# A graph layer's node stage: square root, reciprocal and shift for two groups at once, and the result one step later

### What is the reference?

```python
sc = ...            # x0 @ Wsc0 and x1 with Wsc1, both times a
e0, e1 = f0[edge_src], f1[edge_src]
mid0 = w0 * e0 * sh0
mid1 = w3 * einsum(e1, sh1) / sqrt(3)
mid2, mid3 = w1 * e0 * sh1, w2 * e1 * sh0
# smean: segment_sum(v, edge_dst) / clip(count, 1)
alpha = scal @ Wa * a * inv96
conv = concatenate([scal @ Wl2_s, vec with Wl2_v], axis=1) * a * inv96
y = x + sc + alpha * conv
out = (y - mean(y)) / sqrt(var(y) + 1e-5)      # over the 160 columns
```

### Which lines change?

Square root, reciprocal and shift are made in even steps only, for the two groups that lie five and six behind. fin of a group, until now five steps behind, is written six steps behind. The copy of the transposed x, 512 columns and 128 columns apart so far, is one operation on 640 columns. The waits that count these semaphores follow; no buffer's size and nothing of GpSimd's or TensorE's program is changed.

```diff
--- before.py
+++ after.py
@@ -341,6 +341,14 @@
 
             return RING * i + (b - behind + 1)
 
+        def both(b):
+
+            return slice((b - 6) % RING, (b - 6) % RING + 2)
+
+        def twos(i, b, behind):
+
+            return (RING * i + b - behind) // 2 + 1
+
         def side(h):
             return slice(h * HALF, h * HALF + WP)
 
@@ -774,25 +782,24 @@
 
             def step(i, b):
                 b0, b1 = b % 2, (b - 1) % 2
-                if group_alive(i, b, 5):
-                    past = (b - 5) % RING
+                if b % 2 == 0 and group_alive(i, b, 5):
+                    two = both(b)
 
                     act.wait_ge(stats_ready, groups(i, b, 5))
                     if group_has(i, b, 5 + RING):
-                        act.wait_ge(rstd_ready, groups(i, b, 5 + RING))
+                        act.wait_ge(rstd_ready, twos(i, b, 6 + RING))
                     else:
                         act.wait_ge(table_ready, 1)
-                    nc.scalar.activation(std[:, past], stats[:, past, :, 2], ACT.Sqrt,
+                    nc.scalar.activation(std[:, two], stats[:, two, :, 2], ACT.Sqrt,
                                          scale=1.0 / D, bias=eps[:, 0:1]).then_inc(std_ready, 1)
                 if group_alive(i, b, 0):
 
                     act.wait_ge(xt_ready, groups(i, b))
                     if group_has(i, b, 2):
                         act.wait_ge(sc_ready, groups(i, b, 2))
-                    nc.scalar.activation(xt[:, b0, 0:GROUP].rearrange("p k e -> p (k e)"),
-                                         ps[:, 0, :], ACT.Copy)
-                    nc.scalar.activation(xt[:, b0, GROUP], xt_ps[:, GROUP, :], ACT.Copy
-                                         ).then_inc(xt_out, 1)
+                    nc.scalar.activation(xt[:, b0].rearrange("p k e -> p (k e)"),
+                                         xt_ps[:, 0:GROUP + 1, :].rearrange("p k e -> p (k e)"),
+                                         ACT.Copy).then_inc(xt_out, 1)
                 if group_alive(i, b, 2):
 
                     act.wait_ge(coef_ready, groups(i, b, 2))
@@ -802,11 +809,13 @@
                         last = nc.scalar.activation(agg[:, b0, k, :], agg_ps[b0][:, k, 1:1 + D],
                                                     ACT.Copy, scale=coef[:, b0, k:k + 1])
                     last.then_inc(agg_ready, 1)
-                if group_alive(i, b, 5):
-
-                    act.wait_ge(shift_ready, groups(i, b, 5))
-                    if past % 2 == 0 and group_has(i, b, 5 + RING):
-                        act.wait_ge(stored[past // 2], 16 * (i + (b - 5 - past) // RING))
+                if group_alive(i, b, 6):
+                    past = (b - 6) % RING
+
+                    if past % 2 == 0:
+                        act.wait_ge(shift_ready, twos(i, b, 6))
+                    if past % 2 == 0 and group_has(i, b, 6 + RING):
+                        act.wait_ge(stored[past // 2], 16 * (i + (b - 6 - past) // RING))
                     for k in range(GROUP):
                         last = nc.scalar.activation(fin[:, past, k, :], res[:, past, k, :],
                                                     ACT.Identity, bias=shift[:, past, k:k + 1],
@@ -1030,7 +1039,8 @@
                     res[:, b, 2 * c:2 * c + 2, :].rearrange("p k w -> p w k"))
 
             def step(i, b):
-                b0, past = b % 2, (b - 5) % RING
+                b0 = b % 2
+                two = both(b) if b % 2 == 0 else None
                 if group_alive(i, b, 2):
                     nodes = (RING * i + b - 2) % X_RING
                     g = groups(i, b, 2)
@@ -1054,7 +1064,7 @@
 
                     dve.wait_ge(res_ready, groups(i, b, 4))
                     if group_has(i, b, 4 + RING):
-                        dve.wait_ge(shift_ready, groups(i, b, 4 + RING))
+                        dve.wait_ge(shift_ready, twos(i, b, 4 + RING))
                     take_stats(b, 0)
                 if group_alive(i, b, 2):
                     dve.wait_ge(rcnt_ready, g)
@@ -1066,12 +1076,12 @@
                     dve.wait_ge(ra_ready, g)
                     nc.vector.tensor_tensor(agg_ps[b0][:, :, GRA], agg_ps[b0][:, :, GATE],
                                             ra[:, b0], ALU.mult).then_inc(gra_ready, 1)
-                if group_alive(i, b, 5):
-
-                    dve.wait_ge(std_ready, groups(i, b, 5))
+                if b % 2 == 0 and group_alive(i, b, 5):
+
+                    dve.wait_ge(std_ready, twos(i, b, 6))
                     if group_has(i, b, 5 + RING):
                         dve.wait_ge(fin_ready, groups(i, b, 5 + RING))
-                    nc.vector.reciprocal(rstd[:, past], std[:, past]).then_inc(rstd_ready, 1)
+                    nc.vector.reciprocal(rstd[:, two], std[:, two]).then_inc(rstd_ready, 1)
                 if group_alive(i, b, 2):
                     dve.wait_ge(gra_ready, g)
                     nc.vector.tensor_tensor(coef[:, b0], agg_ps[b0][:, :, GRA], ra[:, b0],
@@ -1086,12 +1096,12 @@
                         column[:].unsqueeze(1).broadcast_to([P, 2 * WC_ROWS, P]),
                         lab[:, b0].rearrange("p k c -> p (k c)").unsqueeze(2)
                         .broadcast_to([P, 2 * WC_ROWS, P]), ALU.is_equal).then_inc(hot_ready, 1)
-                if group_alive(i, b, 5):
-
-                    dve.wait_ge(rstd_ready, groups(i, b, 5))
+                if b % 2 == 0 and group_alive(i, b, 5):
+
+                    dve.wait_ge(rstd_ready, twos(i, b, 6))
                     nc.vector.scalar_tensor_tensor(
-                        out=shift[:, past], in0=stats[:, past, :, 1], scalar=-1.0,
-                        in1=rstd[:, past], op0=ALU.mult, op1=ALU.mult
+                        out=shift[:, two], in0=stats[:, two, :, 1], scalar=-1.0,
+                        in1=rstd[:, two], op0=ALU.mult, op1=ALU.mult
                     ).then_inc(shift_ready, 1)
 
             node_steps(dve, step)
```

### What does the profiler show before the change?

One profiled execution on the slowest core, in us unless ns is written; L12 is line 12 of the kernel. 1 busy time (PEld: TensorE's weight loads), 2 busy tenths in 40 slices (PEclk: granted clock), 3 DMA queues, 4 the chain that ended last, 5 costly groups with the idle time before them and its releaser, 6 DMA issues.

```text
span 1050.2 us, 29299 instructions
## 1 busy us (share of the span) xinstructions
PE 991.4 (94%) x8726; PEld 940.1 (90%) x8726; DVE 907.7 (86%) x3171; ACT 649.1 (62%) x1865; POOL 742.8 (71%) x907
## 2 busy tenths in 40 slices
PE   4869999999999999999999998999999999999993
PEld 3869999999999999999999997988989888898883
DVE  4858888888888888888888886899999999999995
ACT  1324444444444444444444443799999999999997
POOL 6736666666666656666666662898988998899983
PEclk9979999999999999999999998999999999999997
DMA  4743433334333433343333434799999999999992
GB/s 142 191 150 107 114 110 106 105 106 119 106 106 107 117 103 110 105 117 108 106 106 115 109 105 128 210 276 285 290 291 287 291 295 286 297 291 294 302 289 109
DMA packets 86808, 183.57 MB, mean 175 GB/s; under 512 B 17438, under 2 KB 47930, under 8 KB 86651
## 3 DMA queue, kind: packets, MB, share of 16 engines
q1 hardware_dynamic: 67707, 149.09, 45.7%
q0 software_dynamic: 18944, 32.60, 14.8%
HBM read 116.68 MB, written 64.95 MB: 173 GB/s over the span
## 4 chain that ended last, share of the span: by engine, by line
PE 74%; POOL 11%; issue 10%; DMA 2%; DVE 2%; ACT 1%; SPq 0%; POOLq 0%; ACTq 0%; DVEq 0%
PE ps L659 16%; PE ps L672 11%; PE ps L718 9%; PE ps L649 8%; PE ps L728 5%; POOL xa L591 4%; PE ps L667 4%; PE ps L647 4%; PE ps L638 4%; PE ps L632 4%; PE ps L669 3%; PE ps L707 3%; POOL xa L587 2%; PE ps L629 2%; POOL res L610 2%
## 5 line engine op out<-in xcount | busy, mean ns | idle before, releaser
L550 POOL DMA_INDIRECT gat<-table,src_now x392 | 373.4, 953 | 221.6 <-issue 107.5
L771 ACT ACTIVATE z<-ps 128x130 f32<-128x130 f32 x196 | 55.2, 282 | 286.7 <-PE ps L672 283.1
L659 PEld LDWEIGHTS ps<-h_sb,wt 128*128 128x128 f32 x1568 | 209.4, 194 | 10.6
L659 PE MATMUL ps<-h_sb,wt 128*128 128x128 f32 x1568 | 209.9, 278 | 0.0
L718 PE MATMUL ps<-win,hot 60*128 60x162 f32 x2352 | 190.4, 307 | 1.6 <-ACT agg L802 0.2
L718 PEld LDWEIGHTS ps<-win,hot 60*128 60x128 f32 x2352 | 167.0, 187 | 19.1 <-issue 10.9
L811 ACT ACTIVATE fin<-res,shift,rstd 128x160 f32<-128x160 f32 x392 | 172.1, 511 | 13.2 <-DVE shift L1092 12.2
L610 POOL TENSOR_TENSOR res<-agg,pre 128x640 f32<-128x640 f32 x98 | 151.6, 1547 | 14.0 <-ACT agg L802 12.2
L672 PE MATMUL ps<-wy,mid 128*128 128x161 f32 x784 | 151.3, 316 | 0.0
L1084 DVE TENSOR_TENSOR hot<-column,lab 128x768 f32<-128x768 f32 x98 | 144.4, 1474 | 0.5 <-issue 0.5
L909 DVE SCALAR_TENSOR_TENSOR msg<-ps,sha,z 128x161 f32<-128x161 f32 x392 | 132.9, 381 | 0.6 <-issue 0.6
(11 more groups left out here) (99 smaller groups left out, 1855.1 us busy)
## 6 DMA issues: line engine op xcount, KB each, us to landing
win<-rows SPq DMA_DIRECT2D x392, 114.6 KB, 4.7
rows<-msg SPq DMA_DIRECT2D x98, 326.0 KB
xin<-x_g SPq DMA_DIRECT2D x98, 322.0 KB, 6.3
out<-fin SPq DMA_DIRECT2D x49, 640.0 KB, 7.1
gat<-table,src_now POOLq DMA_INDIRECT x392, 2.7
eas<-ea_t SPq DMA_DIRECT2D x5, 512.0 KB
wt<-weights SPq DMA_DIRECT2D x1, 945.5 KB, 4.7
shs<-sh_t SPq DMA_DIRECT2D x1, 752.0 KB
```

Source lines behind the costliest of these rows:

```text
L550: pool.indirect_dma_start(out=gat[:, n, 0:XW], out_offset=None, in_=table, in_offset=bass.IndirectOffsetOnAxis(ap=src_now[:, n:n + 1], axis=0)
L659: last = nc.tensor.matmul(w_ps[:, c, :], wt[:, w:w + P], h_sb[:, b1, :], start=True, stop=True)
```

### What were the times without the change?

| | |
|---|---|
| median of three runs | 1055.94 us (1054.18 to 1056.84) |
| the profiled execution | 1051.91 us, span 1050.2 us |
| TensorE matmul busy over the span | 94% |
| VectorE busy | 86% |
| GpSimd busy | 71% |
| ScalarE busy | 62% |
| node stage, 780 to 860 us: TensorE, VectorE, ScalarE, GpSimd busy | 77.11, 74.18, 75.15, 71.65 of 80 us |
| the same stretch: DMA share, granted clock | 1.01, 1.00 |

### What did the forecast say?

A closed three-step loop through fin and res was to bound the node stage: 4.13 us a step, 0.31 us more, 29 us over 93 steps, plus about 1.5 us at the end, less a few: 1084 us, range 1064 to 1098.

### What happened to the run time?

Change in run time: +4.3%.

The changed kernel takes 1099.09 us (median of 10 runs, 1096.18 to 1102.66) against 1053.43 us of the kernel before in the same measurement: ratio 1.0434, 95% interval 1.0409 to 1.0459, some 46 us more. The forecast was slower, 1084 us, range 1064 to 1098.

A forecast was written before the change was run, and what follows sets the result against it.

The forecast's parts named there:

- The closed loop: Node stage: res starts behind fin, closing a three-step loop through xa, transposes, matmuls, pre, shift or agg, back to fin.
- The length of the loop: Node stage: 3 x 3.82 + 1.1 = 12.55 us, less small deductions some 12.4 us, 4.13 us a step.
- collide less in a longer step: VectorE and GpSimd in the node stage: fewer collisions may give back a few us.
- The old step: Node stage before the change: (868.41 - 860.77) / 2 = 3.82 us a step, some 93 full steps.
- The delay that fin gives to the transposes: TensorE's transposes: res starts 1.75 us later, slack is 0.67 us, so they come about 1.1 us later.
- The saved work: Halved square roots and merged copy: about 0.15 us a step saved on ScalarE and 0.1 us on VectorE.
- The other side: Node stage: loop closes within the old step, VectorE's 0.1 us counts in each, 1048 us; chance of faster 0.07.
- The end: After the last full steps: the last two fins in a row add about 1.5 us.

### Why the direction was right and the size was not

**The cause.** The changed kernel is slower because fin, the normalized result, is written one step later, while two places that wait for it stayed where they were: GpSimd before it overwrites a slot of res (the sum that fin is made from, in a ring of four slots), and SyncE before its store. With both given their old distance (five slots for res, the store a step later) and all the rest of the change kept, the kernel took 1052.56 us, level with the kernel before (ratio 0.9984, 0.9958 to 1.0011). With five slots for res alone it took 1070.66 us, with the later store alone 1098.73 us, against 1099.09 us of the change as it was made. So GpSimd's wait is the main part, some 28 of the 46 us, and SyncE's wait is the rest, which comes back only once the first is gone. The reverse holds too: the old kernel with one slot less for res, which brings fin a step nearer to GpSimd, went from 1055 to 1122.11 us.

**The closed loop: right.** The prediction said that res would begin behind fin instead of behind agg, and that fin, res, xa, transposes, matmuls, pre, agg or shift and fin would close a loop over three steps. The timeline shows it: fin ends at 863.39 us, res begins at 863.56, and TensorE waits for xa. With a fifth slot for res the loop is open, and the step falls from 4.36 to 4.10 us.

**The length of the loop: mis-sized, because two engines collide more and not less.** The prediction put the loop at 12.4 us for three steps, 4.13 us a step, and said that VectorE and GpSimd would collide less in a longer step and give back a few us. That is the step that failed. The loop took 4.36 us a step, 13.1 us for three, and the term that grew is GpSimd's small multiply for xa, 128 columns that the transposes need: 0.41 us in the old timeline, 1.11 in the new one (means over 160 us: 0.53 and 1.10). The 0.70 us stand on the loop; over three steps they are 0.23 us a step, as much as the gap between 4.13 and 4.36. In the old kernel the one-hot operation, VectorE's comparison with two SBUF inputs, mostly met GpSimd's operation on the labels (454 ns in the mean), which held up little: res began 0.08 us after agg, the scaled aggregate that it also waits for, had ended. Pushed back by fin, res now ends while the one-hot operation is in progress, and the multiply behind res pays; the labels' operation is back at 191 ns. With the one-hot operation replaced by one that has a single SBUF input, the multiply took 0.405 us, the step 4.11 us and the kernel 1074.9 us. So 24 of the 46 us went with that operation. Two things are in them. One is the multiply, by the sum above an estimated 0.23 x 93 = 21 us. The other is VectorE's shorter operation (0.95 instead of 1.41 us), which lets shift, the last input of fin, come earlier: fin's wait for shift fell from 13.4 to 0.9 us in 320 us. No run divides the 24 us between the two.

**Smaller sizes in the sum, and some luck.** The old step was read off two shifts as 3.82 us; over 320 us it is 3.90. Against 3.90, a step of 4.13 us is 0.23 us more, over 93 steps 21 us and not 29. That the forecast of 1084 us stood no farther from the measured 1099.09 is luck: its own loop, taken against 3.90 us, would have put it some 8 us lower. The delay that fin gives to the transposes was put at 1.1 us. By the rows it is nearer 1.35: fin ends 1.70 us after the old start of res (862.71 - 861.01), res begins 0.17 us behind fin, and the transposes begin 0.15 us behind xa, which leaves 0.52 of the 0.67 us of slack.

**SyncE's wait: missed.** The prediction followed one waiter for fin and not the other, SyncE's store with the loads of the next windows behind it. It cost nothing in the kernel as changed, since with the store alone moved the time did not change (1098.73 us), but once res had its fifth slot it held 15 to 18 us (1070.66 us with the store as it was, 1052.56 us with the store a step later).

**The saved work: worth nothing measurable.** The prediction valued it at 0.15 us a step on ScalarE and 0.1 us on VectorE. With both waits put right the step was 3.89 us against 3.90 us before, although the square roots were halved and the copy merged. The work did go: between 700 and 1020 us ScalarE was busy 295.1 us there against 304.4 before, 0.11 us a step, and VectorE 295.8 against 302.8 us, 0.09 us a step. Why it bought no time is argued and not shown. The DMA share stood at 0.99 to 1.02 and TensorE was busy 309.4 of 320 us, both as full as before, and the collision had moved on to GpSimd's large multiply (1259 ns in the mean, 1084 before). The other side named in the prediction was 1048 us, if the loop closed within the old step and the saving counted in each. In the changed kernel the loop did not close within the old step, and with both waits put right the saving did not count.

**The end: about right.** An addition of 1.5 us was forecast for the two last fins in a row. From the last matmul of the self-connection to the end of the last fin, the traces show 12.2 us before (1034.59 to 1046.78) and 14.3 us after (1080.61 to 1094.86), 2.1 us more.

### What carries over to other kernels?

Whoever moves a stage one step back in a software pipeline must list every wait on its semaphore, in all engines and in the DMA queue, and see for each whether its old distance is needed; one slot more in the ring or a later waiter gives it back. Here neither of the two places that cost time stood in the diff. A delay on a loop over n steps costs its length divided by n in every step, and the lengths on that loop must be read for the order in which operations will then meet, not for the old one. Some 0.1 us a step saved on ScalarE and on VectorE, beside DMA queues and a TensorE that were nearly full, bought nothing that could be measured here.

### What did the runs show of the hardware?

VectorE's one-hot operation (a comparison with two SBUF inputs, 768 columns) and GpSimd's operations take turns. In the changed kernel the one-hot operation of 1.20 us has the small multiply start 0.35 us after it, the one of 1.54 us has it start 0.69 us after it: both times the one-hot operation ends 0.85 us after the multiply's start, that is, after the GpSimd operation before it gave way. The multiply in its turn ends 0.26 us (866.18 - 865.92) and 0.27 us (870.50 - 870.23) behind the one-hot operation. From these times the one-hot operation waits for the GpSimd operation in progress, runs about 0.85 us (an estimate from the ends above), and holds the next one back. This fits what the Trainium skill, page "SBUF — State Buffer", section "Who interferes with whom", states: a VectorE instruction with two SBUF inputs contends with a GpSimd instruction that reads SBUF, and the shared port pair is an exclusive lock, where the order of issue decides who blocks. By that rule the single-input maximum should leave GpSimd alone, and the trace agrees: 405 ns for the multiply.

The delay in GpSimd's rows is real and not one of the profiler's ends: from the start of the small multiply to that of the large one it is 0.36 us before (862.51 to 862.87) and 1.07 us after (865.07 to 866.14). The Trainium skill, page "Perfetto Trace Analysis", section "GPSIMD Engine Instruction", advises to time that engine by start to start spacing; here both ways give the same 0.7 us.

Unexpected was how far a collision swings with order. With five slots for res, the one-hot operation takes 2.28 us where it starts 0.07 us after res does. In the changed kernel it takes 0.97 us where res (960.31 to 961.85) is nearly done, and the multiply behind it is long all the same:

```profile
960.31 1.54 POOL L618 TENSOR_TENSOR res<-agg,pre 128x640 f32<-128x640 f32 x1 [0.82 <-PE ps L715]
...
961.69 0.97 DVE L1094 TENSOR_TENSOR hot<-column,lab 128x768 f32<-128x768 f32 x1
...
961.80 1.12 POOL L595 TENSOR_TENSOR xa<-xin 128x128 f32<-128x128 f32 x1
```

The mean of the one-hot operation hides this: 1483 ns before and 1410 ns after, in a kernel that is 4% slower.
